# TensorE makes a unit's picks ahead of its wait for the gathered rows

**Trace summary.** One profiled execution on the slowest core, in us unless ns is written; L12 is line 12 of the kernel. 1 busy time (PEld: TensorE's weight loads), 2 busy tenths in 40 slices (PEclk: granted clock), 3 DMA queues, 4 the chain that ended last, 5 costly groups with the idle time before them and its releaser, 6 DMA issues. The chain is left out here.

```text
span 7601.0 us, 146459 instructions
## 1 busy us (share of the span) xinstructions
PE 6371.9 (84%) x45931; PEld 3595.8 (47%) x45931; DVE 6245.8 (82%) x9174; ACT 1663.8 (22%) x2928; POOL 5559.6 (73%) x5779
## 2 busy tenths in 40 slices
PE   2599999999589999999959999999976777777776
PEld 2355555555345555555525555555543444444444
DVE  6588888888478888888838888888877888888886
ACT  0011111111111111111111111111113555455543
POOL 3777777777677777777677777777766777777774
PEclk9999999999799999999969999999987888888886
DMA  9244444444144444444424444444432444444442
GB/s 349 76 114 117 113 112 112 111 114 119 48 102 115 115 116 112 112 110 115 105 53 109 114 114 115 115 112 110 113 84 87 133 134 130 130 132 137 134 130 86
DMA packets 1180172, 884.66 MB, mean 116 GB/s; under 512 B 802627, under 2 KB 954886, under 8 KB 1179462
## 3 DMA queue, kind: packets, MB, share of 16 engines
q1 hardware_dynamic: 731414, 318.67, 16.2%
q10 hardware_dynamic: 262720, 361.38, 13.2%
q0 software_dynamic: 185456, 195.90, 12.3%
HBM read 500.98 MB, written 374.35 MB: 115 GB/s over the span
## 5 line engine op out<-in xcount | busy, mean ns | idle before, releaser
L557 POOL DMA_INDIRECT G<-table,idx x5376 | 5140.6, 956 | 1663.3 <-issue 1656.3
L830 PE MATMUL psN<-oh,pieces 128*64 128x512 bf16 x32928 | 3851.9, 391 | 8.8 <-DVE big L1244 8.8
L1100 DVE TENSOR_SCALAR oh<-away 128x1026 bf16<-128x1026 int16 (+1 forms) x5488 | 3059.8, 621 | 115.9 <-PE psN L830 41.2
L830 PEld LDWEIGHTS psN<-oh,pieces 128*64 128x64 bf16 x32928 | 1859.0, 112 | 1770.5 <-issue 203.7
L656 ACT ACTIVATE So<-psS 128x512 f32<-128x512 f32 x588 | 351.3, 597 | 2977.9 <-PE psS L839 2974.7
L1136 DVE TENSOR_TENSOR_SCAN afill<-keep,afill,psV 128x512 f32<-128x512 uint8 x588 | 747.0, 1270 | 185.9 <-PE psV L856 185.6
L865 PE MATMUL psB<-ident,G 128*128 128x128 f32 x4032 | 634.3, 305 | 240.8 <-DMA G<-table,idx 239.5
L865 PEld LDWEIGHTS psB<-ident,G 128*128 128x128 f32 x4032 | 531.0, 205 | 644.3 <-DMA G<-table,idx 446.2
L1147 DVE TENSOR_TENSOR_SCAN sT<-keep,sT,psN 128x512 f32<-128x512 uint8 x588 | 748.4, 1273 | 99.1 <-ACT psN L652 96.6
L652 ACT ACTIVATE psN<-pre 128x512 f32<-128x512 f32 x588 | 353.8, 602 | 1650.3 <-DVE pre L1140 1408.0
L856 PE MATMUL psV<-ident,V 128*128 128x128 f32 x2352 | 387.0, 287 | 279.7 <-DMA V<-start_rows 251.5
(11 more groups left out here) (144 smaller groups left out, 3393.1 us busy)
## 6 DMA issues: line engine op xcount, KB each, us to landing
V<-start_rows SPq DMA_DIRECT2D x1176, 128.0 KB
sums<-So ACTq DMA_DIRECT2D x1176, 128.0 KB
numden<-So ACTq DMA_DIRECT2D x392, 256.0 KB
G<-table,idx POOLq DMA_INDIRECT x5376
near<-src_rows SPq DMA_DIRECT2D x112, 513.0 KB
start_rows<-So ACTq DMA_DIRECT2D x32, 1617.0 KB, 12.0
keep<-keep_d SPq DMA_DIRECT2D x226, 224.0 KB
maxima<-big ACTq DMA_DIRECT2D x196, 256.0 KB
```

Source lines behind the costliest of these rows:

```text
L557: pool.indirect_dma_start(out=G[:, g, k, h, :], out_offset=None, in_=table, in_offset=bass.IndirectOffsetOnAxis(ap=idx[:, q, c + 2 * k + h ...
L830: ins = pe.matmul(psD[D * h:D * h + D, :], pieces[:, a, s, :], oh[:, n, h, 0:UE], start=(a == 0 and s == 0), stop=False, skip_group_check= ...
L1100: ts(hot_rows(oh_at(q, a), late), away_rows(q, late), float(a), None, ALU.is_equal).then_inc(oh_ready, 1)
```

**Timings so far.**

| | before |
|---|---|
| time, median of 3 runs | 7591.31 us (7589.54 to 7595.54) |
| the profiled execution's own time, its span | 7602.81 us, 7601.0 us |
| mean granted TensorE clock | 0.913 |
| TensorE matmul busy | 6371.9 us (84%) |
| VectorE busy | 6245.8 us (82%) |
| GpSimd busy | 5559.6 us (73%) |
| ScalarE busy | 1663.8 us (22%) |

**Task.**

```python
for l in range(3):                                   # "message rounds"
    m_in = concatenate([x[dst], x[src], edge_attr], axis=1)
    m = relu(m_in @ msg_w[l] + msg_b[l])
    agg = segment_sum(m, dst)
    x = relu(concatenate([x, agg], axis=1) @ upd_w[l] + upd_b[l])

msg = relu(x[src]) + 1e-7                            # "last round"
logits = msg * t
seg_max = segment_max(logits, dst)
e = exp(logits - seg_max[dst])
w = e / segment_sum(e, dst)[dst]
agg = segment_sum(msg * w, dst)
out = relu((agg + x) @ W1 + b1) @ W2 + b2
```

**Modification.** In a message round, a unit that is neither the first of its lap nor dense makes its seven picks right behind the turning of `V`, ahead of the attribute product and the wait for its gathered rows. In the last round the picks of each unit but a lap's first come ahead of the `front` of the unit two further on. The dense unit of a message round and the first unit of every lap keep their order.

```diff
@@ message rounds, TensorE @@
                         ins.then_inc(v_turned, 1)

+                        if x > 0 and not dense(j):
+                            for a in range(x * LAP, (x + 1) * LAP):
+                                pick(t, q, a)
                         pe.wait_ge(attr_ready[r], (w - j) * 8 + 16 * (j // 2) + 16)
                         if not dense(j):
                             pe.wait_ge(pre_ready, freed(w, 2))
...
                         turn_sums(w - 1, 1 - r)
                         if x == 0:
                             pe.wait_ge(pre_ready, freed(w, 1))
-                        for a in range(x * LAP, (x + 1) * LAP):
-                            pick(t, q, a)
+                        if x == 0 or dense(j):
+                            for a in range(x * LAP, (x + 1) * LAP):
+                                pick(t, q, a)
                         if dense(j):
@@ last round, TensorE @@
                 for j in range(TURN):
+                    if j % LAP > 0:
+                        picks(i, j)
                     if not dense(j + 2) and not (last and j >= TURN - 2):
                         front(*after(*after(i, j)))
-                    picks(i, j)
+                    if j % LAP == 0:
+                        picks(i, j)
                     if not (first and j == 0):
                         back(*ahead(i, j))
```

**Forecast.** Gathers were taken to pace the message rounds at 60.7 us a lap; the change's loop makes it near 67, 6.3 more over 3 x 28 laps: +530 us, plus 80 for the clock. Forecast 8200 us, range 7980 to 8400.

**After the run.** New time over old: 1.1152, so slower.

The changed kernel takes 8466.3 us (median of 4 runs, 8461.71 to 8471.27) against 7590.78 us for the kernel before on the same chip: a ratio of 1.1152, 95% interval 1.1139 to 1.1165. That is 875.5 us more, and 66 us above the forecast range. The profiled execution took 8469.62 us, its span is 8467.8 us.

A forecast was written before the change was run, and what follows sets the result against it.

The forecast's parts named there:

- That the gathers set the pace before: Message rounds: POOL's chain of 48 gathers paces the kernel; TensorE waits because rows come just in time.
- filling TensorE's wait for them is worth nothing: Message rounds: putting picks into TensorE's wait for gathered rows removes nothing from POOL's chain.
- The loop through the tiles: Message rounds: picks need tiles made after the previous unit's `pre`, whose successor waits for those picks; 10.1 us a link.
- The link into the dense unit: Message rounds, `pre` of the unit before to `pre` of the dense unit: about 9.1 us, one per lap.
- The gathers' lap: Message rounds: POOL takes 0.956 us plus 0.308 us idle per gather, about 60.7 us per lap of seven units.
- The link behind the lap's first unit: Message rounds, the first link of a lap: about 9.5 us.
- The four links: Message rounds: four or five links of a lap go round the loop at 10.1 us each.
- The clock: TensorE's clock, granted less often with more idling, lengthens its 2.9 us in each link; 80 us added as a guess.
- The last round: A front is needed more than a unit later, so no change expected there, a few us at most.
- The case made for a gain: Message rounds: VectorE's loop fits into POOL's 60.7 us, rounds end some 3 us sooner: 7580 us; faster given 0.05.

**Why the direction was right and the size too small.**

**The main cause.** The change closed a loop through two engines. TensorE's picks of a unit need the last of seven one-hot tiles; VectorE makes them only after `pre` of the unit before (`pre` is its addition of the two parts); `pre` needs the sum of attribute product and gathered rows; and with the change that sum comes after the picks. Once round takes 10.15 us; in the kernel before the same units followed at 7.5 to 9.9 us. Such a distance from one unit's `pre` to the next is called a link here. The lap of seven links went from 59.97 to 70.60 us, and the three message rounds took 879.4 us more, for 875.5 in the whole kernel. With four of the tiles made ahead of the wait for the sum the time fell from 1.115 to 1.0147 times that of before; with the dense unit's picks ahead of the turning of the sums as well, to 0.9993.

**That the gathers set the pace before, and that filling TensorE's wait for them is worth nothing: right.** GpSimd issued a gather every 1.25 us without waiting for another engine, 48 in a lap of 59.97 us. With both four tiles made early and the dense unit's picks put first, TensorE no longer waits for tiles ahead of its picks, and the time is that of before (7585.87 for 7591.78 us). Its waiting for gathered rows fell from 240.8 to 41.0 us there, while that for `V`, whose load for the dense unit stands behind a wait for gathered rows, grew from 251.5 to 454.3 us. The Trainium skill, page "Perfetto Trace Analysis", section "Optimization Strategies", says that where the matmul engine idles for another engine, the one that blocks the path is the one to work on. The trace agrees as far as it goes: 239.5 of TensorE's 240.8 us of idling ahead of the gathered rows were for rows whose issue took GpSimd 60.0 us of a lap of 59.97, and moving work on TensorE left that as it was. No run here made the gathers faster.

**The loop through the tiles, taken as links of 10.1 us in four of a lap's seven units: right.** The links between units 1 to 5 measured 10.14 to 10.15 us, the tiles' end lay 6.78 us behind `pre` where 6.96 was taken, and ScalarE's relu began 2.18 us after `pre`, behind its copy and the issue of its store (0.60 and 0.84 us).

**The link into the dense unit, taken as 9.1 us: the step that failed.** It measured 12.59 us, 3.5 more, in 84 laps some 290 us. The forecast gave no working for its 9.1 us; it is about what its other terms make for picks that start as their tiles come (6.96 + 0.67 + 1.12 and 0.3 for semaphores). But in that unit, which the change leaves alone, the turning of the sums stands ahead of the picks, and it waits for the scan of the unit before. This is the changed kernel there, in time order:

```profile
1244.68 0.69 DVE L1147 TENSOR_TENSOR pre<-afill,psB 128x512 f32<-128x512 f32 x1 [0.93 <-PE psB L868]
...
1247.60 1.28 DVE L1154 TENSOR_TENSOR_SCAN sT<-keep,sT,psN 128x512 f32<-128x512 uint8 x1 [0.44 <-ACT psN L652]
...
1248.93 1.13 PE L839 MATMUL psS<-ident,sT 128*128 128x128 f32 x4 [3.44 <-DVE sT L1154]
...
1249.99 5.71 PE L830 MATMUL psN<-oh,pieces 128*64 128x512 bf16 x42
...
1255.64 1.12 PE L879 MATMUL psN<-At,wc 32*128 32x512 f32 x2
...
1256.87 0.69 DVE L1147 TENSOR_TENSOR pre<-afill,psN 128x512 f32<-128x512 f32 x1 [4.21 <-PE psN L879]
```

3.44 us of idling, then sums, all 42 picks and the product in a row. Before the change TensorE came to this point with the picks of unit 5 still to do behind its sum, and the scan was over by the time it was done (it ended at 1221.94 us):

```profile
1217.87 4.72 PE L830 MATMUL psN<-oh,pieces 128*64 128x512 bf16 x42
...
1223.01 0.64 PE L839 MATMUL psS<-ident,sT 128*128 128x128 f32 x4
...
1223.59 4.73 PE L830 MATMUL psN<-oh,pieces 128*64 128x512 bf16 x42
...
1229.47 0.69 DVE L1140 TENSOR_TENSOR pre<-afill,psN 128x512 f32<-128x512 f32 x1 [3.75 <-PE psN L875]
```

That trace already showed the order and the place (there the link took 11.97 us on average, nearly all of it TensorE's own work). With the dense unit's picks put ahead of the sums in the changed kernel, the link measured 9.67 us and the time 8260.21 us.

The 3.5 us have two parts. In 8 of the 81 laps the granted clock stays at 1.00 through this link, and it takes 10.78 us; in 44 the clock is 0.86 in it, and it takes 12.29 us; in 29 it is 0.74 to 0.75, and it takes 13.56 us. So 1.7 us of the miss are the wait and the order behind it, and 1.8 us, on average, the lower clock that came with the wait. With the dense unit's picks put first the clock stays at 1.00 there in all 81 laps.

**Smaller terms.** The gathers' lap was put at 60.7 us from the page's mean, 0.956 + 0.308. That mean takes in the last round, whose gathers are slower (0.986 us busy, 0.945 in the message rounds): the lap takes 60.0, so 0.7 x 84 = 59 us were missing. The link behind the lap's first unit was put at 9.5 and measured 9.93, 36 us. The four links of 10.15 for 10.1 us are 15 us. On the other side the forecast's links summed to 66.5 us and were called near 67 (42 us), 80 us were added for the clock, and 18 us of 84 full laps were not lost. With the 293 us of the link into the dense unit this makes 263 of the 266 us between 8200 and 8466.3.

**The clock, for which 80 us were added to the loop's links: wrong in place and too small.** In the links between units 1 and 5 TensorE is busy for 7.97 of 10.17 us, and its granted clock stays at 1.00, in all 81 laps. It falls in the link into the dense unit, behind the idling of 3.44 us, comes back to 1.00 and falls again in the next, behind an idling of 0.78 us. These are windows from one `pre` to the next in the changed kernel (busy us of PE, PEld, DVE, ACT, POOL, then PEclk, the DMA's share and GB/s), for units 2 to 3, 5 to 6, and 6 to 0:

```profile
1214.16:1224.33 10.17, 7.97 (x63) 4.27 (x62) 7.42 (x11) 1.20 (x2) 3.39 (x4) 1.00 0.29 76
...
1244.68:1256.87 12.19, 8.63 (x56) 4.20 (x54) 7.41 (x11) 1.80 (x3) 9.14 (x11) 0.86 0.40 98
1256.87:1264.34 7.47, 6.80 (x38) 4.36 (x40) 7.31 (x10) 1.20 (x2) 5.64 (x7) 0.77 0.64 163
```

and the link into the dense unit in the kernel before:

```profile
1217.57:1229.47 11.90, 11.79 (x98) 6.01 (x96) 7.41 (x10) 1.79 (x3) 9.05 (x10) 1.00 0.51 130
```

In the changed kernel's link into the dense unit shown here the lower clock costs 1.5 us (sums 1.13 us for 0.64, picks 5.71 for 4.73). The link behind it takes 7.47 us at either clock. The one after that, behind the lap's first unit, takes 9.56 us in the 57 laps in which the clock stays at 1.00 through both and 10.81 us in the other 24, so 0.4 us of its 9.93 are the clock's too. From these means the clock costs 2.2 us of a lap, some 180 us in 84 laps (an estimate). The larger part, in the link into the dense unit, goes with the wait for the scan and is gone without it; the smaller stays (with the dense unit's picks put first, 9.56 us in 50 laps and 11.51 in the other 31), and what sets it off is not shown.

**The last round, taken as no change: right.** With the change in that round alone the ratio was 0.9994 (0.9985 to 1.0003). There the turned rows are needed more than a unit later, so by the program's order no such loop closes.

**The case made for a gain** had VectorE's loop fit into the gathers' lap and the kernel end at 7580 us. That is close to what the changed kernel shows with four tiles made early and the dense unit's picks put first (7585.87 us, 0.9993 of before, which is no gain that the runs can tell). Such an outcome needs less work between `pre` and the last tile, and a dense unit that does not wait for the scan.

**What to carry to other kernels.**

Before moving work on one engine ahead of a wait, follow what the moved work needs and what the work now behind it releases: if one leads back to the other through another engine, a unit takes the whole way round, however little each engine is busy. Sum that loop for every kind of unit, also those that the edit leaves alone, by walking their instructions in program order against the new time of each input; and compare the sum with the pace of the engine that sets it now, read from rows inside the stage rather than from a mean over the page. Where a transfer is late because its issuer is busy throughout, filling the waits for it gains nothing.

**What the hardware showed that had not been expected.**

The busy share of a link does not tell its clock. At 78% busy (7.97 of 10.17 us), with idle stretches of 0.5 and 1.7 us in each unit, the granted clock was 1.00, the level of 2.4 GHz; the four transposes of the sums took 0.64 us. Behind one idling of 3.44 us the same transposes took 1.13 us, and 42 picks 5.71 us for 4.73; the granted clock of that link was 0.86, so a part of it ran at the level of 1.2 GHz. With the idling at 4.35 us (four tiles ahead of the wait) the transposes took 0.75 us and the 42 picks 6.41, together 7.16 for 6.84 us.

Nor does the length of the idling alone tell it. In all 81 laps of the changed kernel TensorE idles 3.37 to 3.52 us at that place; in 8 of them the clock stayed at 1.00, in 73 it fell. In the kernel before it fell behind an idling of 2.10 us:

```profile
1276.31 1.77 PE L865 MATMUL psB<-ident,G 128*128 128x128 f32 x8 [2.10 <-DMA G<-table,idx]
```

The eight matmuls took 1.77 us there, for 1.16 at a granted clock of 1.00. The Trainium skill, page "TensorE: Matmul & The Clock Gate", section "What's actually happening", says that the clock is gated by how busy the array has lately been, with two levels. The rows agree that it falls behind idling, and their times fit two levels; which stretch of the past decides it, these rows do not tell.
